# A cross-attention pair: one wait taken off the first scores, the turn of the probabilities set ahead of the third sum

## What was changed

The scores of a pair's first batch no longer wait for `cd_out`, the count of the last block of the second batch's K; the waits for the other blocks stay. On VectorE, the reciprocals and the turn of each batch move ahead of the third sum, and the turn gets a wait of its own for the values product of the batch before (`pv_mm`). The last two sums of the next pair's context (combos 5 and 6) move behind block 11 of V. The values product stays where it is on TensorE.

```diff
@@ -792,6 +792,8 @@
                         return
 
                     wait(dve, pt_out, b * 16)
+
+                    wait(dve, pv_mm, b)
                     for j in range(HG):
                         dve.wait_ge(norm_done, b * 4 + (j + 1))
                         i = dve.transpose(turned[:, :, j].rearrange("p k c q -> p c k q"),
@@ -905,25 +907,24 @@
 
                 mask_rows(b1, 1, attend)
                 second_sum(0)
+                inverse(b1, 1, attend)
+                turn(b1, 1, attend)
                 third_sum(0)
-                inverse(b1, 1, attend)
                 mask_next()
                 block_11(0)
                 out(b0, 0)
-                turn(b1, 1, attend)
                 block_10(0)
                 block_01(0)
                 combos((3, 4))
                 mask_rows(b2, 0, project)
                 second_sum(1)
+                inverse(b2, 0, project)
+                turn(b2, 0, project)
                 third_sum(1)
-                inverse(b2, 0, project)
-                combos((5,))
                 out(b1, 1)
-                combos((6,))
                 quad_split()
-                turn(b2, 0, project)
                 block_11(1)
+                combos((5, 6))
                 quad_bias()
                 block_10(1)
                 quad_out()
@@ -1014,8 +1015,8 @@
 
                     if project:
                         pe.wait_ge(q_in[par], q_count())
+
                         pe.wait_ge(m1_out, p * 4 + 2)
-                        pe.wait_ge(cd_out, p * 4 + 2)
                         pe.wait_ge(bd_out, p * 4 + 2)
                     if attend:
                         pe.wait_ge(masked, b1 * 4 + 4)
```

## The computation

```python
q = split_heads(layernorm(x) @ Wq + bq)
k = split_heads(ctx @ Wk + bk)
v = split_heads(ctx @ Wv + bv)
scores = einsum('bhqd,bhkd->bhqk', q, k) / sqrt(32)
scores = where(mask == 0, -1e9, scores)
p = softmax(scores)
x = x + merge_heads(einsum('bhqk,bhkd->bhqd', p, v)) @ Wo + bo
# then: x = x + causal self-attention; x = x + one of eight linear layers
```

## Baseline

| what | value |
|---|---|
| median of three runs | 2362.39 us |
| profiled execution: own time, span | 2364.27 us, 2362.6 us |
| TensorE busy (matmul) | 2288.4 us, 97% |
| VectorE busy | 1670.6 us, 71% |
| ScalarE busy | 1300.2 us, 55% |
| GpSimd busy | 649.0 us, 27% |
| GpSimd, low parts (L175, first form) | 256 of 1296 ns |
| mean granted TensorE clock | 0.988 |

### One profiled run, no edit

One profiled execution on the slowest core, in us unless ns is written; L12 is line 12 of the kernel. 1 busy time (PEld: TensorE's weight loads), 2 busy tenths in 40 slices (PEclk: granted clock), 3 DMA queues, 4 the chain that ended last, 5 costly groups with the idle time before them and its releaser, 6 DMA issues. The chain is left out here.

```text
span 2362.6 us, 75074 instructions
## 1 busy us (share of the span) xinstructions
PE 2288.4 (97%) x28192; PEld 2023.2 (86%) x28192; DVE 1670.6 (71%) x4736; ACT 1300.2 (55%) x3163; POOL 649.0 (27%) x490
## 2 busy tenths in 40 slices
PE   6999999999999999999999999999976999999998
PEld 5889999999999999999999999999975787878786
DVE  7757777777777777777777677777774776676656
ACT  3456666666666666666666666666644323333331
POOL 0024334334334333333333433433412100011110
PEclk9999999999999999999999999999998999999999
DMA  5444444444444444544544544444443011111101
GB/s 183 161 132 151 159 144 144 155 152 142 160 149 138 160 151 141 160 152 135 160 149 139 163 151 135 155 152 144 151 161 114 19 54 55 43 41 40 44 27 54
DMA packets 172940, 296.62 MB, mean 126 GB/s; under 512 B 20436, under 2 KB 102356, under 8 KB 172884
## 3 DMA queue, kind: packets, MB, share of 16 engines
q1 hardware_dynamic: 172884, 295.85, 38.7%
HBM read 203.50 MB, written 92.27 MB: 125 GB/s over the span
## 5 line engine op out<-in xcount | busy, mean ns | idle before, releaser
L175 POOL TENSOR_TENSOR split_lo<-raw,split_hi 128x512 fp32r<-128x512 f32 x256 | 326.5, 1296 | 1130.6 <-DVE raw L159 1130.4
L707 ACT ACTIVATE b_sm<-b_sm,b_rinv 128x256 f32<-128x256 f32 x512 | 218.7, 499 | 177.0 <-DVE b_rinv L788 177.0
L996 PE MATMUL b_ps<-wv_hi,split_hi 128*128 128x256 f32 x1024 | 297.7, 291 | 0.0
L996 PE MATMUL b_ps<-split_hi,wk_hi 128*128 128x256 f32 x1024 | 293.4, 286 | 3.1 <-DVE b_kt L939 3.1
L996 PE MATMUL b_ps<-wv_hi,split_lo 128*128 128x256 f32 x1024 | 291.8, 285 | 4.6
L699 ACT ACTIVATE b_sm<-b_sm,b_low 128x257 f32<-128x257 f32 x512 | 255.0, 500 | 73.2 <-DVE b_low L774 73.1
L996 PE MATMUL b_ps<-split_hi,wk_lo 128*128 128x256 f32 x1024 | 288.8, 282 | 0.0
L996 PE MATMUL b_ps<-wv_lo,split_hi 128*128 128x256 f32 x1024 | 287.5, 281 | 0.0
L996 PE MATMUL b_ps<-split_lo,wk_hi 128*128 128x256 f32 x1024 | 286.7, 280 | 0.0
L175 POOL TENSOR_TENSOR split_lo_rest<-sums,split_hi_rest 128x512 fp32r<-128x512 f32 x192 | 259.8, 1381 | 22.2 <-ACT split_hi_rest L166 22.2
L774 DVE CUSTOM_DVE_ANT_0 b_sm<-b_ps,b_mask 128x257 f32<-128x257 f32 x512 | 189.9, 421 | 83.1 <-issue 83.1
(11 more groups left out here) (198 smaller groups left out, 5845.2 us busy)
## 6 DMA issues: line engine op xcount, KB each, us to landing
raw<-ctx_dram SPq DMA_DIRECT2D x128, 514.0 KB, 4.6
p_scratch<-b_turned SPq DMA_DIRECT2D x128, 512.0 KB, 2.6
b_pt<-p_scratch SPq DMA_DIRECT2D x512, 128.0 KB, 2.9
b_mask_raw<-mask_dram SPq DMA_DIRECT2D x256, 64.2 KB, 2.3
a_x<-x_dram SPq DMA_DIRECT2D x8, 1024.0 KB, 5.2
b_qt<-q_scratch SPq DMA_DIRECT2D x64, 128.0 KB, 2.1
b_x<-x_dram SPq DMA_DIRECT2D x32, 256.0 KB, 4.8
x_scratch<-b_x SPq DMA_DIRECT2D x32, 256.0 KB, 5.3
```

The costliest lines, as they stand in the source:

```text
L175: pool.tensor_tensor(w["x_lo"][par][i], w["x_sum"][i], w["x_hi"][par][i].bitcast(F32), ALU.subtract).then_inc(w["x_lo_done"], 1)
L707: act.activation(sm[:, h, g, 0:NK], sm[:, h, g, 0:NK], ACT.Copy, scale=rinv[:, h, g:g + 1]).then_inc(norm_done, 1)
L996: last = pe.matmul(bank(i)[:, a, :], one[:, d, rows], two[:, d, :], start=(n < 4 and (a, d, k) == (0, 0, 0)), stop=((a, d, k) == (1, 1, 2) ...
```

## Forecast, written ahead of the run

The prediction took TensorE, 97% busy, to bound the attention loop. Its terms, 1.8 + 0.3 - 0.25 = 1.85 us per pair, made 63 x 1.85 = 117 us more: 2478 us, range 2435 to 2520.

## Timing with the edit

The kernel now needs 3.9% more time.

The changed kernel takes 2454.2 us (median of four runs, 2451.56 to 2456.65) against 2362.61 us before in the same measurement: 1.0387 times as long, 95% interval 1.0369 to 1.0405. That is 91.6 us more, or 1.45 us in each of 63 pairs.

What follows compares the result with a forecast made beforehand.

Steps and rivals of the forecast that it cites:

- Main cause: On VectorE, the third sum stands behind the values' wait and the turn, so the sixth product is late: 1.8 us per pair.
- 0.9 us per half: Lateness of TensorE's sixth product in each half of a pair: bank free 2.99 us after the values start, plus 0.1 us.
- the later split: Split ahead of the output projection comes later; with the two late last sums it costs an estimated 0.3 us per pair.
- GpSimd's late start: GpSimd starts its 1.30 us operations only after the two late last sums; with the later split, 0.3 us per pair.
- The removed wait: Twelfth matmul of a pair's first V product no longer waits for the second batch's K block: 0.25 us per pair, 16 us.
- The way to the other side: Turn and third sum hide behind the fifth product, sixth product doesn't wait: 2362.4 - 16 = 2346 us; chance of faster 0.05.

## Looking back

### Why the prediction was right in direction and too high in size

**Main cause, as forecast: the wait inside the turn made the third sum late, and with it the sixth product.** The forecast was that the third sum, which frees the PSUM bank of the sixth product, would have to follow both the values product and the turn. In the changed kernel TensorE starts the sixth product 3.00 us after the values in the first half of a pair (K), against 2.20 us before, with an idle time that ends with the third sum. With the third sum alone put back ahead of the turn, all else as changed, the kernel took 2358.96 us in place of 2454.2 us: 95 us, somewhat more than the whole loss of 91.6 us. With the order kept as changed and only the wait for the values product taken out of the turn, it took 2333.51 us. So neither the order nor the 1.4 us of the turn costs anything by itself; the wait ahead of an operation that TensorE needs does.

**The term that was mis-sized: 0.9 us per half.** It was built as 0.89 us until VectorE learns of the values' end, 1.41 us of turns, 0.69 us of third sum and 0.1 us to reach TensorE. The rows after give 0.86 us until the turn starts, 1.34 us from its start to that of the third sum (the turns' row lasts 1.43 us, but the third sum's row begins 0.09 us before it ends, so a sum of durations is too long), 0.65 us for the third sum and 0.15 us to the matmul: 3.00 us in place of 3.09, so 0.80 us late. In the second half (V) it was 2.91 us, 0.70 us late. Two halves make 1.50 us, not 1.8 us.

**The output projection had slack that the forecast did not count.** In every other pair the projection follows the sixth product, and before the change it waited there already, 0.36 us ahead of its first weights, for the split of the values' output on VectorE. It started 3.96 us after the values before (these at 1013.73) and 4.43 us after the change (values at 1008.82): of 0.70 us delay only 0.47 us reached it. The split itself, moved behind the turn and the third sum, took 0.69 us in place of 1.67 us. So the later split, which the forecast had taken for a cost, was none. Before:

```profile
1017.68 0.19 PEld L73 LDWEIGHTS b_ps<-wo_hi,b_ot_hi 128*128 128x128 f32 x1 [0.36 <-issue]
1017.69 0.49 PE L73 MATMUL b_ps<-wo_hi,b_ot_hi 128*128 128x512 f32 x1 [0.17 <-DVE b_ot_lo L896]
```

After:

```profile
1013.25 0.44 PE L73 MATMUL b_ps<-wo_hi,b_ot_hi 128*128 128x512 f32 x1
```

**GpSimd's late start was right in size.** The forecast had 0.3 us per pair for the last two sums being taken later and for the later split, from a hold of 0.66 us in every other pair, for which it gave no row. TensorE's first product of the next pair waits for GpSimd in the steps without the projection: that stretch grew by 1.28 us, 0.70 us of it at the sixth product, which leaves 0.58 us in every other pair, 0.29 us per pair. With the two sums put early again and all else as changed, the kernel took 2431.17 us, 23 us less, or 0.73 us in every other pair. The 0.58 us is a net: before the change the seventh product waited in these steps for V's block, which VectorE wrote behind the turn, and after it that wait is gone. Idle time ahead of weight loads in the kernel before, from 400 to 1800 us (total, times, longest):

```profile
PEld b_ps L996 <- DVE v L830: 4.2, 26, 0.2
```

**The removed wait gave what was forecast.** The forecast was 0.25 us per pair, 16 us; the wait alone taken from the kernel before gave 2344.88 us against 2362.95 us, 18 us.

**The sum again, with what was measured:** 0.80 + 0.70 for the sixth product, 0.23 / 2 = 0.12 less in front of the projection, 0.29 for GpSimd, 0.25 less for the wait: 1.42 us per pair, and 63 x 1.42 = 89 us, against 117 us forecast and 91.6 us measured. The 0.29 us is what the other terms left of a stretch, so this sum only divides up what the rows show; the runs with one part put back are the test. (The forecast's 117 us on 2362.4 us make 2479 us, where it says 2478.) The way to the other side named in the forecast, that the turn and the third sum would hide behind the fifth product, failed on the wait: they hide there once the turn is free to start before the values, and then the kernel gains more than the 16 us that were set for it: 2333.51 us, 29 us below the kernel before, of which 18 us are the removed wait and some 10 us the projection, which then starts 3.64 us after the values.

### What to carry to other kernels

An in-order engine hands its waits on: before an operation that waits is moved ahead of another, ask who needs the other and when, and count from the end of the wait, not from the free time that the engine has on average (VectorE was busy for 71% of the span). If the wait protects only what a later consumer overwrites, put it at that consumer: here the DMA that writes the DRAM copy needed it, not the turn, and moving it there made 2454.2 us into 2333.51 us. A change of several parts should be run part by part, for here an 18 us gain lay hidden under a 110 us loss.

### What the runs showed of the hardware that was not expected

The split's subtraction on VectorE, two fp32 inputs in SBUF, takes 0.69 us in the changed kernel, where GpSimd is idle, and took 1.67 us in the kernel before, where a subtraction of GpSimd was under way as it started. Timeline before:

```profile
1015.89 1.67 DVE L896 TENSOR_TENSOR b_ot_lo<-b_ot,b_ot_hi 128x512 fp32r<-128x512 f32 x1
```

```profile
1015.67 1.33 POOL L175 TENSOR_TENSOR split_lo<-raw,split_hi 128x512 fp32r<-128x512 f32 x1 [14.72 <-DVE raw L159]
```

Timeline after:

```profile
1012.37 0.69 DVE L898 TENSOR_TENSOR b_ot_lo<-b_ot,b_ot_hi 128x512 fp32r<-128x512 f32 x1
```

Before, the GpSimd operation ends at 1017.00 and the split at 1017.56, 0.56 us later: most of the time that it takes alone. VectorE's operations with an input in PSUM and its turns keep their durations beside GpSimd (the turns at 1017.48 took 1.41 us, the V block at 1018.82 took 0.65 us). The Trainium skill, "SBUF — State Buffer", section "Who interferes with whom", says that a VectorE instruction with two inputs in SBUF contends with a GpSimd instruction that reads SBUF, that such contention is an exclusive lock, and that the order of issue decides which of the two blocks. By that rule the split waits out the GpSimd operation, and the trace agrees: 1.67 us with GpSimd ahead of it, 0.69 us without. In the kernel with the two sums put early, the split began at 1001.74, just before GpSimd at 1001.78, and kept its 0.69 us, while three operations of GpSimd that otherwise take 3.81 us took 4.77 us; a second VectorE operation with both inputs in SBUF (L888) ran in that time too.
